# A graph-attention layer and a two-expert feed-forward in one kernel: the last groups' routing moved in between the first ten expert tiles

## The chip, the cores and the metric

The program runs on one core of a Trainium2 chip. The metric is the device time of one execution in microseconds (us). The core has five engines, each with its own instruction queue that it works off in order: TensorE (PE, with its weight loads as PEld), VectorE (DVE), ScalarE (ACT), GpSimd (POOL) and SyncE (SP). They wait for one another through semaphores.

## The reference

`x` is 128 graphs of 128 nodes with 128 features, `adj` an integer matrix for each graph.

```python
h = layernorm(x)
e_k = leaky_relu(einsum('bid,bjd->bij', h * a_k, h), 0.2)      # k = 0..3
alpha = where(adj == 1, e0, NEG_INF); ... where(adj == 4, e3, alpha)
x = x + softmax(alpha) @ h

h = layernorm(x)
probs = softmax(h @ gate_w + gate_b)                            # 16 experts
top_probs, top_idx = top_k(probs, 2), divided by their sum      # the gates
y_e = (silu(h @ w1[e]) * (h @ w2[e])) @ w3[e]                   # 128 -> 256 -> 128
x = x + sum of the two chosen experts' y_e, each times its gate
```

There are 128 x 128 = 16384 tokens; each goes to two of the sixteen experts. Everything is float32.

## The kernel before

**Attention and routing, in steps.** The 128 graphs are cut into 32 groups (G) of four. A step `s` runs from -1 to G + 5; in one step each engine does its part of several groups, each part a fixed number of steps behind the loading (`on(lag)` is true where group `s - lag` exists). For a group g: the layer norm's statistics (VectorE L786 on) and its reciprocal root by a power (GpSimd L552); h and its transpose; the four score products into `psS` (TensorE L1012, with the penalties of absent edges added at L1016; called S(g) here); the largest of the four (VectorE L776, `select` in the new code); leaky ReLU, row maximum, exponential (ScalarE L636); the transposed weights and the weighted sums (TensorE L1024, L1040); the new rows x + attention (VectorE L842) with their statistics (L748); the router's logits (TensorE L1071, `gates(g)`); scaling and bias, the two best experts (VectorE L866, L870). For each pair j of groups: a one-hot of the choices (L878), the count of earlier tokens of each expert by matmuls (TensorE L1055 to L1061, `places_taken(j)`), the two gates (ScalarE L620 takes the exponential of the gap between the two logits; VectorE L819 to L834, `route(j)`, makes gate and places; GpSimd L562, `second_gate(j)`, the other gate). Then GpSimd sends each group's rows to their places in a list in DRAM, four indirect DMAs a group (L569, `send(g)`).

**The expert tiles.** A tile is 256 rows of the list with one expert (whole), or with two of 128 rows. There are 72 tiles in each of two passes: the first with every token's first choice, the second with its second one. For tile j TensorE multiplies by w1 and w2 (L1124), transposes tile j + 1 (L1138) and multiplies tile j - 1 by w3 (L1148). ScalarE does the silu (L667) and copies the transpose (L671). VectorE multiplies silu and the other half (L964, `hid`), normalizes tile j + 2 (L969) and adds the result of tile j - 1 times its gate (L977, `y`). GpSimd scatters tile j - 1 by two indirect DMAs (L581 in the first pass, L593 in the second). SyncE loads a tile's rows (L435) and copies its expert's weights (L425) into one of twelve slots (S); tile j + 12 is loaded when both scatters of tile j have landed (`s_z`).

**What the tiles wait for at their start.** An expert's list grows from a fixed end, so tiles that are sure to be full can start before all groups are routed. The counts after the first 26 groups (EARLY) give the words of the first 36 tiles: TensorE counts (L1050), VectorE makes the list (`early_list`, L750 on, in step G + 2), TensorE transposes it (L1044) and VectorE copies it to `etable_i` (L896), where SyncE reads it. The words of all other tiles and the padding rows need the full counts: TensorE L1079, VectorE L902 and `lists` (between tiles), the paddings on ScalarE's queue (L676).

The order on each engine is that of the code: `steps(step)` writes the steps out, then `tiles(...)` the tiles: the first ones one by one, with `between(j)` called after tile j, then a loop. Today every engine writes out all of the steps G to G + 5, in which ever fewer groups are left, and the tiles follow on it.

Of the kernel before, what the change touches and what calls it, by code (L numbers as in the profile page):

```python
# [3 lines left out]


def gnn_then_moe(nc: bass.Bass, x, adj, a0, a1, a2, a3, gate_w, gate_b, w1, w2, w3, out):
# [46 lines left out]
    LAST = 5  # L53

# [23 lines left out]
    with ctx:  # L78
# [6 lines left out]
        def sem(name):  # L85
# [8 lines left out]
        late = sb("late", [P, max((3 * K + 6) * C, S * 2 * UP)])  # L94
        hTa = late[:, (2 * K + 6) * C:(3 * K + 6) * C].rearrange("p (k c) -> p k c", k=K), \
            late[:, 0:K * C].rearrange("p (k c) -> p k c", k=K)
        score = late[:, K * C:(K + 1) * C]
        prob = late[:, (K + 1) * C:(K + 3) * C].rearrange("p (q c) -> p q c", q=2)
        adjt = late[:, (K + 3) * C:(K + 5) * C].bitcast(i32).rearrange("p (q c) -> p q c", q=2)
        adjb = late[:, (K + 5) * C:(K + 6) * C].bitcast(bf16)[:, 0:C]  # L100
        pen = late[:, (K + 6) * C:(2 * K + 6) * C].bitcast(bf16).rearrange("p (q k c) -> p q k c", q=2, k=K)
# [4 lines left out]
        norm = sb("norm", [P, 2, 2, T, 2])  # L106
        minus_half = sb("minus_half", [P, 2, T])
# [104 lines left out]
        psX = [bank[0], bank[1]]  # L212
        psY = [bank[2], bank[3]]
# [48 lines left out]
        s_e2 = sem("s_e2")  # L262
        s_den = sem("s_den")
# [32 lines left out]
        CONSTS = 10  # L296
# [21 lines left out]
        LAST_LAG = 6  # L318
# [4 lines left out]

        def to_send(s):

            if s < G + 2:
                return range(max(s - 7, 0), max(s - 6, 0))
            return {G + 2: range(0), G + 3: range(G - 5, G - 3), G + 4: range(G - 3, G - 2)}.get(s, range(G - 2, G))
# [39 lines left out]
        def _(sp):  # L368
# [97 lines left out]
            for u in range(S):  # L466
                load_whole(0, early_word(0, u), u)
# [31 lines left out]
        def _(pool):  # L499
# [3 lines left out]
            nc.gpsimd.memset(before[:, :], 0.0).then_inc(s_const, 1)  # L503
            nc.gpsimd.memset(zeroE[:, :], 0.0).then_inc(s_const, 1)
# [24 lines left out]

            def step(s, on):  # L530
                if on(5):
                    g = s - 5
                    wait(pool, s_scat[g % SB], g // SB * (T * 16))
                    pool.wait_ge(s_sh, s + 1)
                    nc.gpsimd.tensor_copy(stage_v(g % SB)[:, :, DEST].bitcast(i32), dest[:, ds(g * T, T)]
                                          ).then_inc(s_dest, 1)
                    nc.gpsimd.tensor_copy(stage_v(g % SB)[:, :, RSTD:SHIFT + 1], norm[:, (s + 1) % 2, 1, :, :]
                                          ).then_inc(s_dest, 1)
                if s < G + 4:
                    ln, b = norms(s), s % 2  # L540
                    wait(pool, s_st1, min(s + 2, G))
                    wait(pool, s_st2, s - 3)
                    nc.gpsimd.tensor_scalar(veps[:, b, ln, :], stats[:, b, ln, :, 2], 1.0 / D, EPS, ALU.mult, ALU.add
                                            ).then_inc(s_ve, 1)
                    wait(pool, s_sh, s + 1)
                    nc.gpsimd.tensor_scalar(negmean[:, ln, :], stats[:, b, ln, :, 1], -1.0, None, ALU.mult
                                            ).then_inc(s_neg, 1)
                    pool.wait_ge(s_ve, s + 2)
                    wait(pool, s_h, min(s, G))
                    wait(pool, s_scaled, s - 5)  # L550
                    wait(pool, s_dest, 2 * (s - 6) + 2)
                    nc.gpsimd.tensor_tensor(norm[:, b, ln, :, 0], veps[:, b, ln, :], minus_half[:, ln, :],  # L552
                                            ALU.pow).then_inc(s_rs, 1)
                    pool.wait_ge(s_rs, s + 2)
                    pool.wait_ge(s_neg, s + 2)
                    nc.gpsimd.tensor_tensor(norm[:, b, ln, :, 1], negmean[:, ln, :], norm[:, b, ln, :, 0], ALU.mult  # L556
                                            ).then_inc(s_sh, 1)
                if pair(s, 6) is not None:
                    j = pair(s, 6)
                    grp = stage_pair(j)  # L560
                    pool.wait_ge(s_g1, j + 1)
                    nc.gpsimd.tensor_tensor(grp[:, :, G1], e2[:, j % 2, :], grp[:, :, G0], ALU.mult  # L562
                                            ).then_inc(s_g2, 1)
                for g in to_send(s):
                    pool.wait_ge(s_dest, 2 * g + 2)
                    pool.wait_ge(s_slot, g // 2 + 1)
                    pool.wait_ge(s_g2, g // 2 + 1)
                    for t in range(T):
                        pool.indirect_dma_start(  # L569
                            first_list[:, :], bass.IndirectOffsetOnAxis(ap=slot[:, g % SB, t:t + 1], axis=0),  # L570
                            stage_v(g % SB)[:, t, :], None).then_inc(s_scat[g % SB], 16)

            steps(step)

            def first_out(n, u, on):
                if on(-1):
# [622 lines left out]
```

## Time and profile before

| | |
|---|---|
| median of 3 runs | 767.38 us (766.31 to 767.93) |
| the profiled execution | 766.94 us, its span 764.7 us |
| mean granted clock of TensorE | 0.978 |
| PE busy | 689.2 us (90% of the span) |
| DVE, ACT, POOL busy | 517.8, 385.3, 531.6 us |

The profile's second part cuts the span into 40 slices of 19.1 us:

```profile
PE   4788888888888889679999999999999999999991
DVE  3889999999999999766655665655444444444441
ACT  5888888888888885233333333333333333333330
POOL 4245887788778787677777777767676676666663
PEclk9999999999999999679999999999999999999997
```

Each digit is the busy share in tenths; PEclk is the clock granted to TensorE, in tenths of 2.4 GHz. The steps fill slices 0 to 15, the tiles slices 17 to 38. In slices 16 and 17 the grant is below full.

### The profile page before, as it was taken

Reading aid. Unit: us, or ns where it says so; the run is one execution under the profiler, and the core shown is the slowest. Engines: PE = TensorE matmul, PEld = TensorE weight load, DVE = VectorE, ACT = ScalarE, POOL = GpSimd, SP = SyncE. Lnnn points to the kernel's source line nnn. Section 1 sums busy time; section 2 is a strip of 40 time slices with the busy share of each in tenths; the row PEclk is TensorE's granted clock in tenths of the full one; section 3 lists DMA queues with packets and bytes.
Section 4 is the critical chain, followed back from the end, with each engine's and each line's share of the span. In section 5 each row is a group of like instructions: output and inputs, shape, how many; then the busy total and the mean of one; then the engine's idle time right before and its main releaser. Section 6 shows DMA issues by size and latency. Waiting matters only on the chain.

```text
span 764.7 us, 17656 instructions
## 1 busy us (share of the span) xinstructions
PE 689.2 (90%) x4422; PEld 563.3 (74%) x4423; DVE 517.8 (68%) x1770; ACT 385.3 (50%) x947; POOL 531.6 (70%) x668
## 2 busy tenths in 40 slices
PE   4788888888888889679999999999999999999991
PEld 2455555555555556569999999999898999999991
DVE  3889999999999999766655665655444444444441
ACT  5888888888888885233333333333333333333330
POOL 4245887788778787677777777767676676666663
PEclk9999999999999999679999999999999999999997
DMA  6233444443322211087989987675798777777730
GB/s 179 63 97 112 126 125 129 128 135 91 93 88 86 85 46 34 20 251 190 295 282 310 294 260 242 219 251 169 236 307 262 239 243 226 235 232 248 227 112 0
DMA packets 127460, 133.26 MB, mean 174 GB/s; under 512 B 16362, under 2 KB 98545, under 8 KB 127378
## 3 DMA queue, kind: packets, MB, share of 16 engines
q1 hardware_dynamic: 107008, 94.66, 41.0%
q0 software_dynamic: 15616, 34.38, 13.4%
q10 hardware_dynamic: 4754, 3.25, 1.5%
q8 instruction: 36, 0.59, 0.3%
q14 instruction: 46, 0.38, 0.1%
HBM read 52.28 MB, written 41.19 MB: 122 GB/s over the span
## 4 chain that ended last, share of the span: by engine, by line
PE 53%; ACT 21%; issue 13%; POOL 9%; DVE 1%; DMA 0%; POOLq 0%; ACTq 0%; DVEq 0%
PE psS L1124 25%; PE bank L1148 13%; ACT late L628 8%; POOL out_dram L593 8%; ACT late L636 5%; PE bank L1040 5%; ACT h L645 4%; PE bank L1071 3%; PE bank L1138 3%; ACT probT L653 2%; PE bank L995 2%; PE bank L1059 1%; POOL first_list L569 1%; PE psS L1012 0%; DMA X<-in_x_dram 0%
## 5 line engine op out<-in xcount | busy, mean ns | idle before, releaser
L1124 PE MATMUL psS<-xT,late 128*128 128x256 f32 (+1 forms) x1280 | 246.5, 340 | 2.1 <-ACT xT L671 1.5
L964 DVE TENSOR_TENSOR hid<-silu,psS 128x512 f32<-128x512 f32 x144 | 99.1, 688 | 169.6 <-PE psS L1124 164.7
L1124 PEld LDWEIGHTS psS<-xT,late 128*128 128x128 f32 x1280 | 199.3, 192 | 18.8 <-issue 1.8
L593 POOL DMA_INDIRECT out_dram<-xin x144 | 141.6, 984 | 67.4 <-issue 60.0
L667 ACT ACTIVATE silu<-psS 128x512 f32<-128x512 f32 x144 | 86.0, 597 | 200.8 <-PE psS L1124 196.7
L581 POOL DMA_INDIRECT second_list<-xin x144 | 143.4, 996 | 52.4 <-issue 47.8
L569 POOL DMA_INDIRECT first_list<-stage,slot x128 | 133.6, 1044 | 50.1 <-issue 37.1
L1148 PE MATMUL bank<-wts,hid 128*128 (+1 forms) x1152 | 152.5, 275 | 0.7 <-issue 0.7
L1148 PEld LDWEIGHTS bank<-wts,hid 128*128 128x128 f32 x1152 | 140.0, 192 | 1.3 <-issue 1.3
L1012 PE MATMUL psS<-late,hT 128*128 128x512 f32 x256 | 117.5, 602 | 2.8 <-ACT late L628 2.8
L977 DVE SCALAR_TENSOR_TENSOR xin<-bank,xin 128x128 f32<-128x128 f32 x288 | 87.4, 345 | 29.1 <-PE bank L1148 28.2
L671 ACT ACTIVATE xT<-bank 128x256 f32<-128x256 f32 x144 | 55.5, 385 | 76.7 <-PE bank L1138 75.2
L1012 PEld LDWEIGHTS psS<-late,hT 128*128 128x128 f32 x256 | 46.8, 193 | 49.1 <-issue 46.2
L776 DVE TENSOR_REDUCE late<-psS 128x512 f32<-128x2048 f32 x32 | 73.0, 2280 | 7.8 <-PE psS L1016 7.7
L628 ACT ACTIVATE late<-bank,acol 128x512 f32<-128x512 f32 x128 | 77.4, 694 | 0.0
L1040 PE MATMUL bank<-h,probT 128*128 128x128 f32 x256 | 38.0, 293 | 28.4 <-ACT probT L653 28.4
L552 POOL TENSOR_TENSOR norm<-veps,minus_half 128x8 f32<-128x8 f32 (+1 forms) x37 | 61.6, 1665 | 0.0
L1040 PEld LDWEIGHTS bank<-h,probT 128*128 128x128 f32 x256 | 31.8, 195 | 36.0 <-ACT probT L653 36.0
L1138 PE MATMUL bank<-ident,xin 128*128 128x128 f32 x288 | 55.3, 274 | 1.0 <-DVE xin L969 1.0
L645 ACT ACTIVATE h<-X,norm 128x128 f32<-128x128 f32 x128 | 52.9, 499 | 2.3 <-POOL norm L556 2.3
L636 ACT ACTIVATE late<-late,negmax 128x128 f32<-128x128 f32 x128 | 50.1, 417 | 5.5 <-DVE negmax L807 5.5
L1138 PEld LDWEIGHTS bank<-ident,xin 128*128 128x128 f32 x288 | 39.3, 142 | 10.7 <-DVE xin L969 1.1
(154 smaller groups left out, 807.6 us busy)
## 6 DMA issues: line engine op xcount, KB each, us to landing
late<-wts SPq DMA_DIRECT2D x160, 256.0 KB, 3.2
xin<-second_list SPq DMA_DIRECT2D x48, 262.0 KB
X<-in_x_dram SPq DMA_DIRECT2D x32, 256.0 KB, 2.9
late<-in_adj_dram SPq DMA_DIRECT2D x32, 256.0 KB, 3.6
xin<-first_list SPq DMA_DIRECT2D x48, 134.0 KB
xin<-second_list SPq DMA_DIRECT2D x48, 131.0 KB
wts<-in_L_ffn_w_dram SPq DMA_DIRECT2D x48, 128.0 KB
xin<-first_list SPq DMA_DIRECT2D x48, 67.0 KB
```

Of the source, the lines that this page charges most:

```text
L569: pool.indirect_dma_start(first_list[:, :], bass.IndirectOffsetOnAxis(ap=slot[:, g % SB, t:t + 1], axis=0), stage_v(g % SB)[:, t, :], None ...
L581: pool.indirect_dma_start(second_list[:, :], bass.IndirectOffsetOnAxis(ap=xin[:, u, k, SLOT1:SLOT1 + 1].bitcast(i32), axis=0), xin[:, u, k ...
L593: pool.indirect_dma_start(out_rows[:, :], bass.IndirectOffsetOnAxis(ap=xin[:, u, k, DEST:DEST + 1].bitcast(i32), axis=0), xin[:, u, k, 0:D ...
L628: last = nc.scalar.activation(hTa[s % 2][:, k, :], psT[:, :], ACT.Copy, scale=acol[:, k:k + 1])
L636: last = nc.scalar.activation(prob[:, p, c], prob[:, p, c], ACT.Exp, bias=negmax[:, p, t:t + 1], accum_out=rowsum[:, p, t:t + 1])
L964: v.tensor_tensor(hid[:, w, :], silu[:, w, :], psU[w], ALU.mult).then_inc(s_hid[u % TURNS], 1)
L977: last = v.scalar_tensor_tensor(at, psY[1 - w][:, t * D:(t + 1) * D], xin[:, k, t, GATE[r]:GATE[r] + 1], at, ALU.mult, ALU.add)
L1012: mm(psS[:, t, :], hT[:, g % 2, t * D:(t + 1) * D], hTa[g % 2][:, :, t * D:(t + 1) * D], start=True, stop=False)
L1040: last = mm(psO[:, c], probT[:, c], h[:, g % HB, c], start=True, stop=True)
L1124: last = mm(out[:, c * W2 + rows.start:c * W2 + rows.stop], at[:, half * H + c * P:half * H + (c + 1) * P], xT[:, w, rows], start=True, st ...
L1138: last = nc.tensor.transpose(psX[1 - w][:, t * P:(t + 1) * P], xin[:, k, t, ROW:ROW2], ident[:, :])
L1148: last = mm(psY[1 - w][:, t * D:(t + 1) * D], hid[:, 1 - w, at:at + P], wts[:, ds(e[t] * EW + (UP + c * D), D)], start=(c == 0), stop=(c = ...
```

## The change

The steps now end at s = G (LAST_LAG 1 instead of 6). What was in the steps after that is written out by hand on each engine: some of it directly behind the steps, the rest by a `last_groups(j)` that is called after expert tile j, up to tile 9. The parts themselves become functions of the group (their bodies are those of the steps before, with the same waits unless shown).

- `early_list` goes from step G + 2 to the beginning of step G on VectorE, `early_words` (the copy to `etable_i`) into the same step. The count behind it is taken on TensorE in `gates(27)`, into `psL` instead of `psT`, and the list waits for `gates(27)`.
- The exponential of the last two pairs (14 and 15) goes from ScalarE to GpSimd, as a power of e (`ratio`).
- `lists` starts at tile 10, the paddings at tile 17 with two a tile, the table at tiles 20 and 23.
- The attention's buffers in `late` move behind the first three tiles' weights (FREE), so that SyncE loads three tiles before it waits for the last transposed weights (`s_probTp`).
- The tiles' transposes use the two halves of one PSUM bank (`psX`), their results the banks `psO` and `psE`, as `psL` is still used by the routing.

```diff
-        LAST_LAG = 6
+        LAST_LAG = 1
...
-        psX = [bank[0], bank[1]]
-        psY = [bank[2], bank[3]]
+        psX = [psT[:, 0:W2], psT[:, W2:2 * W2]]
+        psY = [psO, psE]
...  SyncE
             for u in range(S):
+                if u == FREE:
+                    sp.wait_ge(s_probTp, G)
                 load_whole(0, early_word(0, u), u)
...  GpSimd
+            nc.gpsimd.memset(euler[:, :], math.e).then_inc(s_const, 1)
...
+            def ratio(j):
+                pool.wait_ge(s_gap, j + 1)
+                wait(pool, s_g2, j - 1)
+                nc.gpsimd.tensor_tensor(e2[:, j % 2, :], euler[:, :], gap[:, j % 2, :], ALU.pow).then_inc(s_e2p, 1)
+
             steps(step)
+            places_and_norms(G - 4)
+            norms_of(G + 1)
+            second_gate(G // 2 - 3)
+            send(G - 6)
+            places_and_norms(G - 3)
+            norms_of(G + 2)
+            send(G - 5)
+            places_and_norms(G - 2)
+            norms_of(G + 3)
+            places_and_norms(G - 1)
+
+            def last_groups(j):
+                if j == 0:
+                    ratio(G // 2 - 2)
+                if j == 3:
+                    second_gate(G // 2 - 2)
+                    send(G - 4)
+                if j == 4:
+                    send(G - 3)
+                if j == 5:
+                    ratio(G // 2 - 1)
+                if j == 8:
+                    second_gate(G // 2 - 1)
+                    send(G - 2)
+                if j == 9:
+                    send(G - 1)
...
-            tiles(pool, first_out, 0, 0)
+            tiles(pool, first_out, 0, 0, 1, last_groups)
...  ScalarE
             steps(step)
+            ratio(G // 2 - 3)
+            turned_rows(G - 3)
+            weights(G - 1)
+            turned_weights(G - 1)
...
+                if j == -1:
+                    turned_rows(G - 2)
+                if j == 1:
+                    turned_rows(G - 1)
...
+                for e in range(2 * (j - PADS), 2 * (j - PADS) + 2):
...  VectorE
             def early_list():
                 dve.wait_ge(s_ecount, 1)
-                link(v.tensor_copy(ecount_i[:, :], psT[:, 0:E]))
+                dve.wait_ge(s_L, EARLY + 2)
+                link(v.tensor_copy(ecount_i[:, :], psL[:, AT + T2 * TOP * E:AT + T2 * TOP * E + E]))
...
+            def route(j):
+                q, grp = j % 2, stage_pair(j)
+                if j < G // 2 - 2:
+                    dve.wait_ge(s_e2, j + 1)
+                else:
+                    dve.wait_ge(s_e2p, j + 1 - (G // 2 - 2))
...
             def step(s, on):
                 if s == 0:
                     constants()
+                if s == G:
+                    early_list()
                 if on(2):
+                    select(s - 2)
...
+                    second_stats(s - 3)
+                if s == G:
+                    early_words()
                 if on(5):
+                    top(s - 5)
                 if pair(s, 5) is not None:
+                    choices(pair(s, 5))
...
             steps(step)
+            select(G - 1)
+            inverse_sums(G - 2)
+            leaky(G - 1)
+            scale(G - 4)
+            negative_max(G - 1)
+            logits(G - 4)
+            new_rows(G - 2)
+            second_stats(G - 2)
+            route(G // 2 - 3)
+            top(G - 4)
+
+            def last_groups(j):
+                if j == -2:
+                    inverse_sums(G - 1)
+                    new_rows(G - 1)
+                    second_stats(G - 1)
+                if j == -1:
+                    scale(G - 3)
+                    logits(G - 3)
+                    top(G - 3)
+                if j == 0:
+                    choices(G // 2 - 2)
+                if j == 1:
+                    scale(G - 2)
+                    logits(G - 2)
+                if j == 2:
+                    route(G // 2 - 2)
+                if j == 3:
+                    top(G - 2)
+                if j == 4:
+                    scale(G - 1)
+                    logits(G - 1)
+                    top(G - 1)
+                if j == 5:
+                    choices(G // 2 - 1)
+                if j == 7:
+                    route(G // 2 - 1)
+                if j == LISTS - 1:
+                    dve.wait_ge(s_count, 1)
...
+                if j >= LISTS:
+                    lists(j - LISTS - 2)
...  TensorE, in step, behind the score products
+                if s == G:
+                    pe.wait_ge(s_etab, 1)
+                    mm(psT[0:1, P:2 * P], etable[:, 0:1], ident[:, :], start=True, stop=True).then_inc(s_etabT, 1)
...  in gates(g), behind its waits
+                if g + 5 == EARLY + 6:
+                    pe.wait_ge(s_before, EARLY // 2)
+                    at = AT + T2 * TOP * E
+                    mm(psL[:, at:at + E], ones[:, :], before[:, 0:E], start=True, stop=True).then_inc(s_ecount, 1)
...
             steps(step)
+            turn_new_rows(G - 3)
+            turn_weights(G - 1)
+            weighted_sums(G - 1)
+            turn_new_rows(G - 2)
+
+            def last_groups(j):
+                if j == -1:
+                    gates(G - 3)
+                if j == 0:
+                    turn_new_rows(G - 1)
+                if j == 1:
+                    places_taken(G // 2 - 2)
+                    gates(G - 2)
+                    pe.wait_ge(s_x1T, G)
+                if j == 3:
+                    gates(G - 1)
+                if j == 6:
+                    places_taken(G // 2 - 1)
+                if j == LISTS - 2:
+                    pe.wait_ge(s_before, G // 2)
+                    pe.wait_ge(s_hit, G // 2)
+                    mm(psL[:, 0:TOP * E], ones[:, :], before[:, :], start=True, stop=True).then_inc(s_count, 1)
```

## Rows read from the trace of the kernel before

**Rows 1.** Busy time by stretch: span, each engine's busy us, granted clock, DMA share, GB/s.
```profile
core 0: us, PE busy (x) PEld busy (x) DVE busy (x) ACT busy (x) POOL busy (x), PEclk, DMA share, GB/s
306.00:331.60 25.60, 14.72 (x77) 11.95 (x76) 19.46 (x126) 4.77 (x16) 16.61 (x31) 0.59 0.24 75
335.70:540.00 204.30, 203.96 (x1472) 191.66 (x1473) 124.89 (x373) 69.36 (x141) 149.69 (x152) 1.00 0.78 249
```

**Rows 2.** Instructions in order of time, TensorE: start, us, line, count, idle before.
```profile
297.05 0.96 PE L1071 MATMUL bank<-gwc,x1T 128*128 128x16 f32 x8
297.86 3.68 PE L1012 MATMUL psS<-late,hT 128*128 128x512 f32 x8
301.38 1.03 PE L1016 MATMUL psS<-late,identb 128*128 128x512 bf16 x4
...
310.69 2.08 PE L1040 MATMUL bank<-h,probT 128*128 128x128 f32 x8 [0.25 <-ACT probT L653]
...
331.60 3.38 PE L1124 MATMUL psS<-xT,late 128*128 128x256 f32 x8 [0.47 <-ACT xT L671]
...
335.67 1.99 PE L1124 MATMUL psS<-xT,late 128*128 128x256 f32 x8 [0.47 <-ACT xT L671]
...
358.57 1.89 PE L1124 MATMUL psS<-xT,late 128*128 128x256 f32 x8
```

**Rows 3.** Instructions in order of time, VectorE, steps 32 to 35.
```profile
295.10 2.27 DVE L776 TENSOR_REDUCE late<-psS 128x512 f32<-128x2048 f32 x1
...
298.92 1.12 DVE L842 SCALAR_TENSOR_TENSOR stage<-bank,rinv,X 128x128 f32<-128x128 f32 x4
...
300.75 0.39 DVE L866 MAX8 best<-logit 128x8 f32<-128x16 f32 x4
...
302.92 2.28 DVE L776 TENSOR_REDUCE late<-psS 128x512 f32<-128x2048 f32 x1
...
307.65 0.20 DVE L829 RECIPROCAL stage<-den 128x8 f32<-128x8 f32 x1
...
318.71 0.16 DVE L752 CAST ecount_i<-bank 128x16 int32<-128x16 f32 x1
...
321.36 0.22 DVE L801 TENSOR_TENSOR scaled<-bank,norm 128x64 f32<-128x64 f32 x1
```

**Rows 4.** Busy time by stretch, around the fall and return of the clock.
```profile
306.00:308.00 2.00, 0.24 (x3) 0.14 (x2) 1.72 (x9) 0.87 (x5) 1.75 (x7) 1.00 0.10 34
308.00:310.00 2.00, 0.63 (x6) 0.66 (x7) 1.97 (x9) 0.78 (x5) 1.18 (x3) 1.00 0.00 0
310.00:312.00 2.00, 1.75 (x11) 1.51 (x9) 1.07 (x14) 1.09 (x2) 1.39 (x3) 0.64 0.13 43
...
334.00:336.00 2.00, 1.53 (x8) 1.08 (x7) 0.92 (x3) 0.69 (x2) 1.70 (x2) 0.89 0.87 265
```

**Rows 5.** Instructions in order of time, GpSimd.
```profile
280.77 2.11 POOL L552 TENSOR_TENSOR norm<-veps,minus_half 128x8 f32<-128x8 f32 x1
...
307.99 0.22 POOL L562 TENSOR_TENSOR stage<-e,stage 128x8 f32<-128x8 f32 x1
...
313.95 0.20 POOL L535 COPY stage<-dest 128x4 int32<-128x4 int32 x1
...
316.34 0.19 POOL L535 COPY stage<-dest 128x4 int32<-128x4 int32 x1
...
322.55 0.21 POOL L562 TENSOR_TENSOR stage<-e,stage 128x8 f32<-128x8 f32 x1 [3.96 <-DVE stage L829]
...
328.51 0.96 POOL L569 DMA_INDIRECT first_list<-stage,slot  x1 [0.30 <-issue]
...
351.43 0.99 POOL L581 DMA_INDIRECT second_list<-xin  x1 [0.30 <-issue]
```

**Rows 6.** SyncE's issues in order of time; then page part 6: KB, us to landing.
```profile
354.82 0.39 SPq L435 DMA_DIRECT2D xin<-first_list  x1
...
366.16 0.39 SPq L435 DMA_DIRECT2D xin<-first_list  x1
...
late<-wts SPq DMA_DIRECT2D x160, 256.0 KB, 3.2
```

More of the change, by code:

```diff
@@ L539, in step @@
[L539 to L557, printed above, removed]
@@ new lines, in new_rows @@
+            def new_rows(g):
+                dve.wait_ge(s_O, g + 1)
+                dve.wait_ge(s_rinv, g + 1)
+                wait(dve, s_scat[g % SB], g // SB * (T * 16))
+                for t in range(T):
+                    last = v.scalar_tensor_tensor(stage_v(g % SB)[:, t, 0:D], psO[:, t * D:(t + 1) * D],
+                                                  rinv[:, g % 2, t:t + 1], X[:, g % XQ, t * D:(t + 1) * D],
+                                                  ALU.mult, ALU.add)
+                last.then_inc(s_x1, 1)
@@ new lines, in penalties, with second_stats @@
+            def penalties(g):
+                dve.wait_ge(s_adjb, g + 1)
+                wait(dve, s_S, g - 1)
+                for k in range(K):
+                    last = v.tensor_scalar(pen[:, g % 2, k, :], adjb, float(k + 1), NEG_INF / SLOPE,
+                                           ALU.not_equal, ALU.mult)
+                last.then_inc(s_pen, 1)
+            def second_stats(g):
+                dve.wait_ge(s_x1, g + 1)
+                wait(dve, s_sh, g + 4)
+                for t in range(0, T, 2):
+                    last = two_stats(g % 2, 1, t, stage_v(g % SB)[:, t:t + 2, 0:D].rearrange("p t d -> p d t"))
+                last.then_inc(s_st2, 1)
@@ new lines, in top @@
+            def top(g):
+                h0 = g % 2
+                dve.wait_ge(s_logit, g + 1)
+                wait(dve, s_oh, g // 2)
+                for t in range(T):
+                    last = v.max(best[:, h0 * T + t, :], logit[:, t, :])
+                last.then_inc(s_best, 1)
+                dve.wait_ge(s_best, g + 1)
+                for t in range(T):
+                    last = v.max_index(bestix[:, h0 * T + t, :], best[:, h0 * T + t, :], logit[:, t, :])
+                last.then_inc(s_bestix, 1)
@@ new lines, in weighted_sums, with places_taken @@
+            def weighted_sums(g):
+                pe.wait_ge(s_probT, g + 1)
+                for t in range(T):
+                    c = slice(t * D, (t + 1) * D)
+                    last = mm(psO[:, c], probT[:, c], h[:, g % HB, c], start=True, stop=True)
+                last.then_inc(s_O, 1)
+            def places_taken(j):
+                pe.wait_ge(s_oh, j + 1)
+                wait(pe, s_before, j)
+                wait(pe, s_hit, j)
+                LE = TOP * E
+                at = psL[:, AT:AT + T2 * LE].rearrange("p (t e) -> p t e", e=LE)
+                oh = onehot[:, j % 2, :, :]
+                mm(at, unit[:, :], base[:, :].unsqueeze(1).to_broadcast([P, T2, LE]), start=True, stop=False)
+                mm(at, lower[:, :], oh, start=False, stop=False)
+                for t in range(T2 - 1):
+                    n = T2 - 1 - t
+                    mm(at[:, t + 1:, :], ones[:, :], oh[:, t:t + 1, :].to_broadcast([P, n, LE]),
+                       start=False, stop=False)
+                mm(at, ones[:, :], before[:, :].unsqueeze(1).to_broadcast([P, T2, LE]), start=False, stop=True
+                   ).then_inc(s_cum, 1)
@@ new lines, in gates @@
+            def gates(g):
+                pe.wait_ge(s_x1T, g + 1)
+                pe.wait_ge(s_gwc, 1)
+                wait(pe, s_scaled, g)
+                wait(pe, s_hit, max(g - 1, 0) // 2)
+                if g + 5 == EARLY + 6:
+                    pe.wait_ge(s_before, EARLY // 2)
+                    at = AT + T2 * TOP * E
+                    mm(psL[:, at:at + E], ones[:, :], before[:, 0:E], start=True, stop=True).then_inc(s_ecount, 1)
+                for t in range(T):
+                    c = (g % 2 * T + t) * E
+                    last = mm(psL[:, c:c + E], x1T[:, t * D:(t + 1) * D], gwc[:, :], start=True, stop=True)
+                last.then_inc(s_L, 1)
```

425 lines of the change are left out of this document (196 added, 229 removed).

## The prediction

> **What bounds the kernel now.** I read the busy time by stretch first [rows 1]. Three stages follow one another: the attention steps (to 306 us), a stretch in which the steps run empty (306 to 331.6), and 144 expert tiles (from 331.6). In the tiles TensorE is busy 203.96 of 204.30 us, so the tiles last as long as TensorE needs. Between two tile starts lie 2.84 us (358.57 is tile 9: 335.67 for tile 1, 2.95 for that one and 7 times 2.84) [rows 2]. In the stretch between, TensorE is busy 14.72 of 25.60 us at a mean granted clock of 0.59. That stretch is what the change attacks, and whatever is won or lost up to the moment when TensorE flows again is carried to the end unaltered. So I compare one clock time: the start of tile 9, now 358.57, because the last group's routing is written out ahead of it. I then read the order of time on VectorE [rows 3], the granted clock [rows 4] and GpSimd's and SyncE's queues [rows 5, 6].
>
> **Part 1: the early list moves up, on VectorE.** In step 32 VectorE turns to `select(30)` at 295.10 [rows 3]. Now `early_list` stands ahead of it, and it waits for `gates(27)`, TensorE's L1071 at 297.05, which ends at 298.01 [rows 2]. So VectorE waits 2.9 us, then does the list, 318.71 to 321.36 = 2.65 us. `select(30)` starts at 300.7, 5.6 us late. Queued behind it: the rest of step 32, and on TensorE S(31) (L1012, 297.86), which needs `select(30)` done; that takes 2.3 us (295.10), so S(31) starts at 303.0. TensorE thus idles 5 us (298.0 to 303.0), where today it has no gap.
>
> S(31) takes 4.5 us at full clock (297.86, and its last four matmuls at 301.38 with 1.03) [rows 2]. What is its clock? In the trace TensorE does 0.24 us of work between 306 and 308 and 0.63 between 308 and 310, and the grant is 0.64 in the next 2 us (it falls from 2.4 to 1.2 GHz); it is back at 0.89 in 334 to 336, in the third to fifth us after work had resumed at 331.6 without a break [rows 2, 4]. If S(31) is treated likewise, its first 3 to 4 us run at half clock and it loses 1.5 to 2 us. The ends are 0 (no drop) and 4.5 (all of it slow); I take 1.9. The Trainium skill, TensorE: Matmul & The Clock Gate, "What's actually happening", says that the throttled state is the default and activity releases it. By that rule alone S(31) starts slow after its gap; a reading by the last busy stretch would leave it at full clock, and the forecast below would be 1.9 us lower. The trace has one such fall and leans to the rule.
>
> `early_words` needs the transposed list, which TensorE makes after S(31): 303.0 + 4.5 + 1.9 + 0.4 (estimate) = 309.8, against 306.4 when VectorE gets there (300.7 plus 295.10 to 300.75). Then copy, `top`, `choices`: 0.3 + 2.2 (300.75 to 302.92) [rows 3]. Step 32 ends at 312.3 instead of 302.92.
>
> **Part 2: GpSimd is stopped by it.** `second_gate(13)` waits for the reciprocal in `route(13)`. Today this is 307.65, 4.7 us after the end of step 32 [rows 3], and GpSimd takes it up at 307.99 without a wait [rows 5]. In the new order `new_rows(30)` and `second_stats(30)` come ahead of `route(13)`: 1.8 us more (298.92 to 300.75). So 312.3 + 4.7 + 1.8 + 0.1 = 318.9. GpSimd, done with `norms_of(33)` at about 308.7 (`second_stats(29)` is through at 306.4, and this work takes up to 2.4: 313.95 to 316.34), stands 10 us. Today it stands 3.96 us later on, at 322.55; that wait goes.
>
> **Part 3: GpSimd's queue up to `ratio(15)`, which VectorE waits for.** GpSimd now carries six groups of sends, two powers and the tiles' scatters in one fixed order. One indirect DMA of a send costs 0.96 us and a gap of 0.30 (328.51), together 1.27 by the starts; one of a tile 0.99 + 0.30 = 1.29 (351.43), so a tile's two 2.58 [rows 5]. From 318.9 on:
> gate and `send(26)` 5.95 (307.99 to 313.95); places and norms of 29 and 30 2.4 (313.95 to 316.34); `send(27)` 5.1; places and norms again 2.4 and the last places 0.3; `ratio(14)` 1.9; tiles 0 to 2 7.7; gate and `send(28)` 5.95; tile 3 2.6; `send(29)` 5.1; tile 4 2.6; `ratio(15)` 1.9. Sum 43.9.
> The power on 128x8 is not in the trace as a ratio; its nearest row is the norm's power of the same shape, 2.11 us (280.77) [rows 5], and others of this line go down to the 1.04 of 128x4; I take 1.9, ends 1.04 and 2.2, for both together minus 1.7 to plus 0.6. All of these find their input ready: the rows of tiles 0 to 4 are finished on VectorE long before.
> So `ratio(15)` ends at 318.9 + 43.9 = 362.8. VectorE then needs 0.6 to `before` (den, hit, before), TensorE 0.3 for the count, which stands ahead of tile 9 in its queue: tile 9 starts at 363.7. The wait of `route(15)` blocks VectorE's `hid(8)` as well, and TensorE can do nothing but tile 8 without it.
>
> **Part 4: would TensorE be there?** In the trace `select(31)` at 302.92 leads to the last weighted sums (L1040) at 310.69: 7.8 us [rows 2, 3]. From 312.3 that is 320.1. Then come these sums, a turning of rows, tile 0's transposes and `gates(29)`: between 2.5 and 5 us, by L1071's 0.96 and S(31)'s pace at full clock and L1040's 2.08 at half (I take 4). Tile 0 starts at about 324, 7.6 us ahead of 331.60. Its loads are no limit: the words are there at 310 and three loads don't wait for more. To tile 9 it takes 4.1 (first tile, 331.60 to 335.67) + 8 times 2.84 + the written-out work on TensorE: two gates 0.8 each (297.05 to 297.86), two `places_taken` (estimate from L1071: the same) and a turning of 0.5, 3.7 in all + 0.9 for the wait on `turned_rows(31)`, which itself waits for `gates(30)`. That is 355.4. So TensorE would be there 8 us before the count may start, and GpSimd decides. In the stop of about 8 us the clock falls, and as with tile 0 today the first tile costs 4.1 instead of 2.84: 1.2 more.
>
> **Parts at nothing.** VectorE's pieces between tiles are 0.3 to 1.5 us; it is busy 124.89 of 204.30 us [rows 1], which leaves 1.1 of each 2.84; without this cover a piece would cost its excess, under 0.5. Two paddings a tile instead of one on ScalarE, ten tiles later: busy 69.36 of 204.30; SyncE needs the table only for tile 36, some 75 us after tile 9. If that cover went, tile 36 would wait. The turned tiles' new PSUM halves and one more memset at the start: no queue is longer where it counts.
>
> **The sum.** Tile 9: 363.7 + 1.2 - 358.57 = 6.3 us later, and nothing behind it changes. The profiled execution took 766.94 (span 764.7 and 2.2 around it), 0.4 under the median of the three runs shown (767.38). 766.94 + 6.3 = 773.2. Bounds: S(31) at full clock minus 1.9, all at half plus 2.5; the powers minus 1.7 to plus 0.6; the restart 0 instead of 1.2: from 768.4 to 776.3.
>
> **Rivals.**
> 1. *GpSimd's wait is not last* (faster). Were `ratio(15)` ready when VectorE comes to it, tile 9 would start at 355.4, 3.2 us early: 763.7; with S(31) and the first tile at full clock some 5 us less, 758. The point from which it decides: `ratio(15)` must end by about 354, nine us earlier than summed. For it: TensorE's own part of the drain does get shorter by 7.6 us. Against: every indirect DMA in the trace takes its 1.27 us, and GpSimd's order is fixed.
> 2. *The ring of twelve slots* (about the same, or slower by less). After `ratio(15)` come tiles 5 to 7, gate and `send(30)`, tile 8, `send(31)`: 7.7 + 5.95 + 2.6 + 5.1 = 21.4, so tile 9's second scatter starts at 362.8 + 21.4 + 1.3 = 385.5. Today SyncE reloads a slot 3.4 us after this (351.43 to 354.82, tile 12) to 7.0 (tile 15: 366.16, six scatters of 1.29 after 351.43 being 359.2) [rows 5, 6]; with 0.8 to the weights' copy (estimate) and 3.2 until it landed, tile 21 starts at 392.9 to 396.5. Today: 358.57 + 12 times 2.84 = 392.65. So even without the stop at tile 8 it would be 0.3 to 3.9 us late: 767.2 to 770.8. In the forecast tile 21 comes at 399, 2.5 us behind that bound: hidden there.
> 3. *Worse*: TensorE at half clock through the whole of steps 32 and 33, or scatters, loads and doubled paddings colliding after tile 9: 9 to 14 us late, 776 to 781. For it: the mean grant of 0.59 over 306 to 331.6 today [rows 1].
> 4. *The early words come no earlier*, so that the change doesn't do what it says: by the steps above they are there at 310, and today the list itself ends at 321.36 [rows 3]; no chance.
>
> **How the numbers follow.** Forecast 0.68, own range 768.4 to 776.3. Rival 1 0.17; rival 2 0.07 (0.05 of it within 0.2%, or 1.5 us, which is about what a measurement of this kernel can tell from no change); rival 3 0.08. Faster 0.17, same 0.05, slower 0.78. The range takes in the forecast, rival 2 and nearly all of rival 3: 766 to 780.
>
> **What would show it.** VectorE: a wait of about 3 us ahead of the early list on TensorE, `select(30)` near 300.7. TensorE: a gap of 5 us ahead of S(31). GpSimd: about 10 us idle before `second_gate(13)`, then none until tile 5. TensorE and VectorE: a stop of some 8 us around tile 8 that ends with `ratio(15)`. I am wrong if tile 9 starts before 358.6, or if the tiles after it stop again.

## The result, and the profile after

The changed kernel takes 776.97 us (median, 775.8 to 778.1) against 767.35 us (766.31 to 767.93) of the kernel before: a ratio of 1.0127 with a 95% interval of 1.0113 to 1.014. It is 9.6 us slower. The profiled execution took 775.73 us with a span of 774.0 us, 9.3 us more span than before.

The first view is the busy time by stretch, over the two stretches of [rows 1].

```profile
core 0: us, PE busy (x) PEld busy (x) DVE busy (x) ACT busy (x) POOL busy (x), PEclk, DMA share, GB/s
306.00:331.60 25.60, 21.19 (x117) 16.81 (x116) 18.27 (x85) 8.24 (x20) 11.57 (x19) 0.79 0.51 159
335.70:540.00 204.30, 195.06 (x1370) 181.01 (x1369) 123.18 (x402) 63.04 (x132) 146.29 (x151) 0.97 0.73 233
```

The change does what it says: in the stretch that ran empty TensorE is now busy 21.19 us instead of 14.72, and the granted clock is 0.79 instead of 0.59. But the stretch of the tiles, which TensorE filled (203.96 of 204.30 us in [rows 1]), has lost 9 us of work. TensorE in order of time shows where; the lines that answer to [rows 2] are S(31) at 302.77, tile 0 at 323.83, tile 9 at 362.80 and tile 10 at 368.19.

```profile
296.67 1.04 PE L1218 MATMUL bank<-gwc,x1T 128*128 128x16 f32 x8
302.77 5.49 PE L1148 MATMUL psS<-late,hT 128*128 128x512 f32 x8 [5.05 <-DVE late L835]
...
323.83 3.49 PE L1288 MATMUL psS<-xT,late 128*128 128x256 f32 x8
...
362.65 0.21 PE L1243 MATMUL bank<-before,ones 128*128 128x32 bf16 x1 [7.49 <-DVE before L887]
362.80 3.75 PE L1288 MATMUL psS<-xT,late 128*128 128x256 f32 x8
366.35 0.63 PE L1302 MATMUL bank<-ident,xin 128*128 128x128 f32 x2
366.77 1.58 PE L1312 MATMUL bank<-wts,hid 128*128 x8
368.19 1.89 PE L1288 MATMUL psS<-xT,late 128*128 128x256 f32 x8
```

Two stops are new, 5.05 us ahead of S(31) and 7.49 us ahead of the count that stands before tile 9 ("the stop at tile 8" in what follows). Each names VectorE, and each is followed by slow matmuls (5.49 us for eight that took 3.68 in [rows 2]; 3.75, which is half the pace, for a tile's eight that took 1.89). The granted clock by stretch, to be held against [rows 4], shows the same:

```profile
298.00:300.00 2.00, 0.00 (x0) 0.00 (x0) 1.76 (x12) 0.00 (x0) 1.38 (x3) 0.90 0.00 0
300.00:302.00 2.00, 0.00 (x0) 0.00 (x0) 1.93 (x4) 0.00 (x0) 1.69 (x2) 0.50 0.10 34
...
304.00:306.00 2.00, 2.00 (x3) 0.77 (x3) 1.97 (x8) 1.65 (x8) 0.98 (x3) 0.50 0.18 60
306.00:308.00 2.00, 2.00 (x5) 0.73 (x4) 0.03 (x1) 0.00 (x0) 1.65 (x4) 0.89 0.00 0
...
363.00:366.00 3.00, 3.00 (x8) 2.34 (x9) 1.68 (x6) 0.60 (x1) 2.14 (x3) 0.50 0.72 223
366.00:368.00 2.00, 2.00 (x11) 1.80 (x10) 1.20 (x3) 0.38 (x1) 1.64 (x2) 0.53 0.37 134
```

VectorE in order of time explains the first stop; the lines answer to [rows 3].

```profile
297.82 0.17 DVE L815 CAST ecount_i<-bank 128x16 int32<-128x16 f32 x1 [3.04 <-PE bank L1218]
...
300.34 2.28 DVE L835 TENSOR_REDUCE late<-psS 128x512 f32<-128x2048 f32 x1
...
309.47 0.28 DVE L952 CAST etable_i<-bank 1x128 int32<-1x128 f32 x1 [3.44 <-PE bank L1157]
...
311.84 2.28 DVE L835 TENSOR_REDUCE late<-psS 128x512 f32<-128x2048 f32 x1
...
317.94 0.20 DVE L891 RECIPROCAL stage<-den 128x8 f32<-128x8 f32 x1
```

The early list waits 3.04 us for `gates(27)` (L1218, with the count just ahead of it), works until `select(30)` at 300.34, and the early words wait again, 3.44 us, for the transposed list that TensorE can make only behind S(31). `route(13)` has its reciprocal at 318.1 instead of 307.9, and GpSimd, in order of time (to be held against [rows 5]), stands until then:

```profile
318.22 0.21 POOL L566 TENSOR_TENSOR stage<-e,stage 128x8 f32<-128x8 f32 x1 [10.21 <-DVE stage L891]
...
334.55 1.64 POOL L590 TENSOR_TENSOR e<-euler,gap 128x8 f32<-128x8 f32 x1
...
360.26 1.70 POOL L590 TENSOR_TENSOR e<-euler,gap 128x8 f32<-128x8 f32 x1
```

The last of these lines is `ratio(15)`; when it ends, at 361.96, VectorE goes on, and after that TensorE. The waits between 298 and 450 us, in the columns engine, tile and line, releaser, total, times and longest, show the wait on `ratio(15)` (`den`), and something that the prediction does not have: ScalarE's silu is late on "issue", and VectorE's `hid` is late on silu.

```profile
ACT silu L724 <- issue: 23.8, 10, 2.8
...
DVE hid L1100 <- ACT silu L724: 20.5, 14, 2.4
...
DVE den L881 <- POOL e L590: 9.0, 1, 9.0
```

The table has the starts of some tiles on TensorE, for both kernels and for those of the experiments (read from the traces, us). Starts and spans are those of one profiled execution, the medians those of all of a kernel's runs: the profiled execution is the slowest one of ratio_first, both and pads_single (`both` 774.08 us) and the fastest one of list_later and ratio_spread.

| kernel | tile 0 | 9 | 10 | 18 | 20 | 25 | 36 | span | median |
|---|---|---|---|---|---|---|---|---|---|
| before | 331.6 | 358.6 | 361.4 | 384.4 | 390.0 | 404.2 | 435.5 | 764.7 | 767.35 |
| changed | 323.8 | 362.8 | 368.2 | 390.9 | 397.0 | 413.3 | 446.4 | 774.0 | 776.97 |
| list_later | 317.1 | 356.3 | 361.6 | 384.3 | 390.4 | 406.4 | 439.3 | 766.9 | 771.22 |
| ratio_first | 324.6 | 356.2 | 359.1 | 381.9 | 391.1 | 415.5 | 449.8 | 777.7 | 778.71 |
| pads_later | 324.8 | 363.9 | 369.4 | 392.2 | 398.3 | 414.4 | 445.9 | 775.2 | 777.01 |
| both | 318.4 | 349.7 | 352.6 | 375.3 | 384.4 | 409.7 | 444.3 | 772.1 | 770.02 |
| pads_single | 325.0 | 364.0 | 369.7 | 392.4 | 398.1 | 412.3 | 443.5 | 771.3 | 771.87 |
| list_single | 317.8 | 356.7 | 362.2 | 385.0 | 390.6 | 404.9 | 436.1 | 763.7 | 765.19 |
| ratio_spread | 324.4 | 355.6 | 358.5 | 381.2 | 387.4 | 403.5 | 439.7 | 766.1 | 769.22 |
| all_spread | 318.4 | 350.0 | 352.9 | 375.7 | 381.4 | 395.6 | 428.6 | 757.7 | 759.80 |

In the changed kernel tile 9 starts 4.2 us late, tile 10 6.8 us, tile 18 6.5 us and tile 36 10.9 us: 4.4 us are lost from tile 18 to tile 36 (4.2 from tile 10 on), where nothing stops for long. At the last scatter it is 10.7 us (764.29 against 753.56); what follows the last scatter took 9.7 us instead of 11.1, and so the span is 9.3 us longer. These 9.7 us are no chance of one run: they come again, at 9.65 to 9.75, in the six kernels below that keep the sends packed, and are 7.9 in the two that spread them. No run shows why.

### The profile page after: what moved, and what is told of

Same layout as the page of the kernel before. It is cut to its first block, busy times and chain, and to the rows that moved or that the text cites. A ratio compares the mean times of both kernels' runs of the same rounds, so it can differ in the third digit from the quotient of the medians.

```text
span 774.0 us, 17652 instructions
## 1 busy us (share of the span) xinstructions
PE 692.0 (89%) x4422; PEld 564.2 (73%) x4423; DVE 517.8 (67%) x1770; ACT 383.1 (49%) x945; POOL 529.4 (68%) x671
## 4 chain that ended last, share of the span: by engine, by line
PE 52%; ACT 21%; issue 14%; POOL 9%; DVE 2%; DMA 1%; POOLq 0%; SPq 0%; ACTq 0%; DVEq 0%
PE psS L1288 24%; PE bank L1312 12%; ACT late L695 8%; POOL out_dram L638 6%; ACT late L666 6%; PE bank L1188 4%; ACT h L704 4%; PE bank L1302 3%; PE bank L1218 3%; ACT probT L673 2%; PE bank L1131 2%; POOL first_list L573 2%; PE psS L1148 1%; POOL second_list L626 1%; PE bank L1202 1%
## 5 line engine op out<-in xcount | busy, mean ns | idle before, releaser
L1288 PE MATMUL psS<-xT,late 128*128 128x256 f32 (+1 forms) x1280 | 249.2, 342 | 3.8 <-issue 1.9
L638 POOL DMA_INDIRECT out_dram<-xin x144 | 139.8, 971 | 68.9 <-issue 63.2
L626 POOL DMA_INDIRECT second_list<-xin x144 | 140.8, 978 | 56.0 <-issue 51.5
L1148 PE MATMUL psS<-late,hT 128*128 128x512 f32 x256 | 119.2, 609 | 7.9 <-DVE late L835 5.1
L1302 PE MATMUL bank<-ident,xin 128*128 128x128 f32 x288 | 55.5, 275 | 0.0
```

Of the source, the lines that this page charges most:

```text
L626: pool.indirect_dma_start(second_list[:, :], bass.IndirectOffsetOnAxis(ap=xin[:, u, k, SLOT1:SLOT1 + 1].bitcast(i32), axis=0), xin[:, u, k ...
L638: pool.indirect_dma_start(out_rows[:, :], bass.IndirectOffsetOnAxis(ap=xin[:, u, k, DEST:DEST + 1].bitcast(i32), axis=0), xin[:, u, k, 0:D ...
L1148: mm(psS[:, t, :], hT[:, g % 2, t * D:(t + 1) * D], hTa[g % 2][:, :, t * D:(t + 1) * D], start=True, stop=False)
L1288: last = mm(out[:, c * W2 + rows.start:c * W2 + rows.stop], at[:, half * H + c * P:half * H + (c + 1) * P], xT[:, w, rows], start=True, st ...
L1302: last = nc.tensor.transpose(psX[1 - w][:, t * P:(t + 1) * P], xin[:, k, t, ROW:ROW2], ident[:, :])
```

## Experiments

The theory after this reading: (1) the early list's place in step 32 costs what it holds up on VectorE and TensorE; (2) `ratio(15)`, late in GpSimd's queue, makes the stop at tile 8; (3) something between tiles 18 and 36, paddings or transfers, costs 4 us. The rivals: GpSimd's queue costs the same whatever its order, by way of the ring of twelve slots; and the DMA traffic, not ScalarE, widens the tiles. Runs that were compared shared their runs of the kernel before: 767.02 us for the first four, 766.82 us for the last four. Ratios are to these.

**The early list later.** VectorE makes the list behind the statistics of group 29 and copies the words behind the choices; TensorE transposes the list behind the weighted sums.

```diff
-                if s == G:
-                    early_list()
...
                 if on(3):
                     second_stats(s - 3)
                 if s == G:
-                    early_words()
+                    early_list()
...
                     choices(pair(s, 5))
+                if s == G:
+                    early_words()
...
-                if s == G:
-                    pe.wait_ge(s_etab, 1)
-                    mm(psT[0:1, P:2 * P], etable[:, 0:1], ident[:, :], start=True, stop=True).then_inc(s_etabT, 1)
...
                 if on(2):
                     weighted_sums(s - 2)
+                if s == G:
+                    pe.wait_ge(s_etab, 1)
+                    mm(psT[0:1, P:2 * P], etable[:, 0:1], ident[:, :], start=True, stop=True).then_inc(s_etabT, 1)
```

> The changed kernel with the early list behind second_stats(29) on VectorE in the same step, its transposition behind the weighted sums on TensorE and its copy behind the choices. Theory (the list's wait at the head of VectorE's queue delays S(31) and with it GpSimd): no wait of 3 us, no gap of 5 us before S(31), GpSimd takes up second_gate(13) near 312.4 (307.65 of the kernel before + the list's 2.65 + the copy 0.3 + the 1.8 of new_rows and second_stats) instead of 318.2; all behind it moves up by 5.8 us, tile 10 starts near 362.4 instead of 368.2, and the time is about 771.2. Rival (GpSimd's backlog after tile 9 and the slots decide, whatever happens before): GpSimd starts its backlog 5.8 us earlier too, so it moves with it, 771 to 773. Rival (the place of the list costs nothing, TensorE's stop at tile 8 hides it): 777.

Measured: 771.22 us (768.86 to 773.79), ratio 1.0057 (1.0038 to 1.0076): 5.8 us less than the changed kernel, as expected. TensorE in order of time, for the rows of the changed kernel above, and VectorE's copy of the words:

```profile
297.67 3.68 PE L1148 MATMUL psS<-late,hT 128*128 128x512 f32 x8
...
317.08 1.97 PE L1288 MATMUL psS<-xT,late 128*128 128x256 f32 x8
```

```profile
305.23 0.27 DVE L952 CAST etable_i<-bank 1x128 int32<-1x128 f32 x1
```

S(31) runs without a gap at full clock, and tile 0 starts 6.7 us earlier still. The words stand later in the order, but they do not come later: VectorE copies them at 305.23 us, and at 309.47 in the changed kernel. The list's place at the head of step 32 gained nothing. The stop ahead of tile 9 stays, and tile 10 starts at 361.6, level with the kernel before.

**ratio(15) first.** On GpSimd it moves from tile 5 to tile 3, ahead of `second_gate(14)`.

```diff
                 if j == 3:
+                    ratio(G // 2 - 1)
                     second_gate(G // 2 - 2)
                     send(G - 4)
...
-                if j == 5:
-                    ratio(G // 2 - 1)
```

> The changed kernel with ratio(15) ahead of second_gate(14) and send(28) in GpSimd's queue instead of behind tile 4. Theory (the stop at tile 8 is GpSimd's ratio(15) being late): the stop of 7.5 us and the slow restart go, tile 10 starts near 355 instead of 368.2. If the stop were all, the time would be about 764. With the ring of twelve slots behind it (GpSimd's work up to tile 9's scatter is the same, 384.7 for its second one, and 3.4 to 7 us to the reload, then 4 us): tile 21 not before 392.1 to 395.7 instead of 400.1, so 4.4 to 8 us faster than the changed kernel, 769 to 772.5. Rival (the stop is not caused by the order of GpSimd's queue): 777.

Measured: 778.71 us (777.13 to 779.77), ratio 1.0144 (1.0127 to 1.016): not faster, where the theory had 769 to 772.5. The rival's 777 is near, but not its reason: the stop at tile 8 is gone (tile 9 at 356.2), and the time comes back at tiles 20 to 25. Three views of the place: GpSimd, SyncE's queue and TensorE in order of time.

```profile
389.71 0.99 POOL L625 DMA_INDIRECT second_list<-xin  x1 [0.30 <-issue]
```

```profile
393.43 0.38 SPq L436 DMA_DIRECT2D xin<-first_list  x1
394.17 0.49 SPq L426 DMA_DIRECT2D late<-wts  x1
```

```profile
384.79 1.97 PE L1287 MATMUL psS<-xT,late 128*128 128x256 f32 x8
391.06 3.02 PE L1287 MATMUL psS<-xT,late 128*128 128x256 f32 x8
396.62 0.56 PE L1301 MATMUL bank<-ident,xin 128*128 128x128 f32 x2 [2.54 <-DVE xin L1104]
398.95 2.49 PE L1287 MATMUL psS<-xT,late 128*128 128x256 f32 x8
```

Tile 9's second scatter starts at 389.71 behind two groups' sends, SyncE reloads the slot from 393.43, TensorE waits 2.54 us for the rows of tile 21, which uses it, and that tile starts at 398.95, 7.9 us after tile 20. This is rival 2 of the prediction, larger than it was sized there. So the 7.49 us stop ahead of tile 9 was not a price that could simply be taken away: the ring stood behind it.

**The second list's paddings later** (from tile 37 on, still two a tile).

```diff
-                    if E <= e < 2 * E:
-                        pad(1, second_list, ROW2, e - E)
+                for e in range(2 * (j - 37), 2 * (j - 37) + 2):
+                    if 0 <= e < E:
+                        pad(1, second_list, ROW2, e)
```

> The changed kernel with the second list's sixteen paddings behind tile 36 (two a tile) instead of from tile 25 on. Between tile 18 and tile 36 the changed kernel loses 4.3 us to the one before, about half of it from tile 25 on. Theory (two paddings a tile crowd the loads): the 2.3 us lost from tile 25 on go, about 774.7. Rival (the reloads are late because GpSimd's scatters are late): no change, 777.

Measured: 777.01 us (776.82 to 780.21), ratio 1.0142 (1.0118 to 1.0165): no change. Read by the time alone this speaks against the paddings. The table says otherwise: from tile 18 to tile 36 the changed kernel takes 55.5 us, the kernel before 51.1 and this one 53.7; from tile 36 to 48 it takes 36.0 where both others take 34.6. The wide tiles moved with the paddings, and the price was paid in another place.

**The early list later and ratio(15) first, and on VectorE `route(13)` ahead of the new rows of group 30:**

```diff
+            route(G // 2 - 3)
             new_rows(G - 2)
             second_stats(G - 2)
-            route(G // 2 - 3)
```

> list_later and ratio_first together, and route(13) ahead of new_rows(30) as in the kernel before. Theory: GpSimd takes up second_gate(13) near 310.6, 7.6 us earlier than in the changed kernel, and nothing stops TensorE at tile 8; then the ring decides: tile 9's second scatter near 377, tile 21 not before 384.5 to 388 against 392.65 in the kernel before, so 759 to 763, and up to 4 us more if the crowding of loads from tile 19 on stays. Rival (GpSimd simply has too much work among the first tiles for the change to pay in any order): 767 or more.

Measured: 770.02 us (768.75 to 774.08), ratio 1.004 (1.0028 to 1.0052), a miss. Tile 9 starts at 349.7, 9 us ahead of the kernel before, and at tile 25 all of it is gone (409.7 against 404.2): the ring again, as VectorE waits 17.7 us for loaded rows between 350 and 420 us. The time alone would also fit the rival (767 or more in any order); the spread sends below decide between them.

**One padding a tile.** ScalarE's timeline in the changed kernel (start, us, engine; ACTq is its queue's DMA issues) shows what the two paddings do to it:

```profile
399.62 0.38 ACT L728 ACTIVATE xT<-bank 128x256 f32<-128x256 f32 x1
400.83 1.39 ACTq L733 DMA_DIRECT2D first_list<-padding  x2
402.32 0.60 ACT L724 ACTIVATE silu<-psS 128x512 f32<-128x512 f32 x1 [2.32 <-issue]
402.81 0.38 ACT L728 ACTIVATE xT<-bank 128x256 f32<-128x256 f32 x1
403.49 2.27 ACTq L733 DMA_DIRECT2D first_list<-padding  x2
405.87 0.60 ACT L724 ACTIVATE silu<-psS 128x512 f32<-128x512 f32 x1 [2.68 <-issue]
```

The kernel before, with one a tile, has the same engine so:

```profile
390.21 0.34 ACTq L676 DMA_DIRECT2D first_list<-padding  x1
391.16 0.60 ACT L667 ACTIVATE silu<-psS 128x512 f32<-128x512 f32 x1 [1.37 <-PE psS L1124]
```

A pair takes 1.4 to 2.3 us from the start of the first issue to the end of the second, a single issue 0.34 to 0.39. Counted from the end of xT to the end of the last issue, so with whatever stands ahead of each issue, the 16 pairs take 1.3 to 2.7 us (mean 2.1) and 19 single ones of the kernel before (384 to 450 us) 0.6 to 1.3 (mean 0.86). In a tile of 2.84 us silu and xT leave ScalarE 1.86 us, and the pair with what comes ahead of it is longer: between the end of xT at 400.00 and the end of the pair at 402.22 lie 2.22 us. So silu waits on "issue" instead of on TensorE. The edit gives each tile one padding, the first list in tiles 15 to 30 and the second in 31 to 46:

```diff
-    PADS = LISTS + 7
+    PADS = LISTS + 5
...
-                for e in range(2 * (j - PADS), 2 * (j - PADS) + 2):
-                    if 0 <= e < E:
-                        pad(0, first_list, ROW, e)
-                    if E <= e < 2 * E:
-                        pad(1, second_list, ROW2, e - E)
+                if 0 <= j - PADS < E:
+                    pad(0, first_list, ROW, j - PADS)
+                if E <= j - PADS < 2 * E:
+                    pad(1, second_list, ROW2, j - PADS - E)
```

> The changed kernel with one padding a tile instead of two (first list in turns 15 to 30, second list in turns 31 to 46). In the changed kernel's trace a pair of padding issues holds ScalarE's queue for 1.4 to 2.3 us of a tile of 2.84 us in which silu and xT take another 0.98, and from tile 18 to tile 36 the tiles lie 0.24 us wider than before; a single issue took 0.34 us in the kernel before. Theory A (ScalarE's queue is the bound of these tiles): the 4.2 us come back, 772 to 773.5 us, tile 36 some 4 us earlier. Theory B (the widening is DMA traffic, or the ring of twelve slots behind GpSimd): nothing comes back, 776 to 778 us. If the later paddings hold up the load of tile 36, a stop ahead of tile 36 shows and part of the gain is lost.

Measured: 771.87 us (771.39 to 773.38), ratio 1.0066 (1.0053 to 1.0079), 5 us less than the changed kernel. From tile 18 to tile 36 it takes 51.1 us, to the tenth what the kernel before takes. ScalarE's waits between 385 and 450 us, in the changed kernel:

```profile
ACT silu L724 <- issue: 21.9, 9, 2.8
ACT silu L724 <- PE psS L1288: 20.1, 12, 2.2
```

and with one padding a tile, where the wait on "issue" is gone:

```profile
ACT silu L724 <- PE psS L1287: 32.3, 23, 1.7
```

The tiles' own loads and scatters are the same in both kernels, but fewer paddings are written in this stretch, so the bytes alone would not decide. The waits do: between 385 and 450 us no engine of the changed kernel waits for a DMA. So it was not the traffic that widened these tiles.

**The list later and one padding a tile.**

> The early list made behind the statistics of group 29, its words behind the selection of group 31 (771.2 us by itself), and one padding a tile besides. Theory A (the two prices, the selection of group 31 and the doubled paddings, add): 771.2 - 4.2 = 767.0 us (766 to 768.5), level with the kernel before. Theory B (paddings are not the price): 771 us again. The stop at tile 8 stays in both (9 us).

Measured: 765.19 us (764.84 to 772.35), ratio 0.9987 (0.9971 to 1.0003), level with the kernel before. (The words stand ahead of `select(31)`, as in list_later, and not behind it as the expectation says.) By the medians the paddings are worth 6.0 us here (771.22 to 765.19), by the profiled spans 3.2; list_later's own runs spread over 4.9 us, so neither is sharp. From tile 18 to tile 36 list_later takes 55.0 us and this kernel 51.1.

**ratio(15) first, the sends spread.** The groups' scatters are put between more tiles, with GpSimd's first two turns written out:

```diff
                 if j == 3:
+                    ratio(G // 2 - 1)
                     second_gate(G // 2 - 2)
                     send(G - 4)
-                if j == 4:
-                    send(G - 3)
-                if j == 5:
-                    ratio(G // 2 - 1)
                 if j == 8:
+                    send(G - 3)
+                if j == 14:
                     second_gate(G // 2 - 1)
                     send(G - 2)
-                if j == 9:
+                if j == 20:
                     send(G - 1)
```

> The changed kernel with ratio(15) ahead of second_gate(14) on GpSimd, as in the run that gave 778.7 us, but with the four groups' scatters spread: group 28 behind tile 2's scatters, 29 behind tile 7's, 30 behind tile 13's, 31 behind tile 19's. Theory A (with the stop at tile 8 gone, GpSimd's queue and the ring of twelve slots set the stops at tiles 20 to 24, where 12 us were lost): scatters of tiles 8 to 12 come 5 to 10 us earlier, the stop at 20 to 24 goes and at most 4 us are lost at tiles 32 to 36: 767 to 771 us. Theory B (the stop there is DMA traffic or the early loads, not GpSimd's order): 777 to 780 us as before the spreading.

Measured: 769.22 us (767.99 to 769.66), ratio 1.0032 (1.002 to 1.0044), 9.5 us less than with the sends packed. (Some 1.8 us of that lie behind the last scatter, 7.9 us for 9.75, by the two profiles.) GpSimd does the same work; only its order is another. VectorE's wait for loaded rows between 375 and 420 us, with the sends packed (ratio_first):

```profile
DVE xin L1104 <- DMA xin<-first_list: 16.7, 6, 5.7
```

and spread:

```profile
DVE hid L1099 <- ACT silu L723: 12.8, 9, 1.8
DVE xin L1104 <- DMA xin<-first_list: 3.6, 3, 1.5
```

The ring's wait falls from 16.7 to 3.6 us, and what now comes first is silu, late by the paddings that this kernel still issues in pairs.

**All of it together.** The list later, `route(13)` first, `ratio(15)` behind tile 3, the sends of groups 28 to 31 behind tiles 3, 7, 13 and 19, one padding a tile.

> All together: early list later, route(13) ahead of the new rows of group 30, ratio(15) behind tile 3's scatters, scatters of groups 28, 29, 30 and 31 behind tiles 3, 7, 13 and 19, one padding a tile. By the sum of the separate prices (both 770.0 us; paddings 3.7 us of it; the stops at tiles 20 to 24 10 to 14 us of it, of which GpSimd's whole queue takes back up to 4 at tiles 32 to 36): 758 to 764 us, under the kernel before. If spreading does not help, 766 us.

Measured: 759.80 us (757.47 to 760.6), ratio 0.9899 (0.9884 to 0.9914): 7.0 us faster than the kernel before and 1% under it. Tile 36 starts at 428.6, 6.9 us ahead of the kernel before; that this equals the gain is chance. At the last scatter the lead is 3.7 us (749.83 against 753.56): tiles 36 to 48 take 36.4 us for 34.6, with VectorE waiting for loaded rows again. The other 3.3 us lie behind the last scatter (7.9 us for 11.1), for which no run shows the reason. Tile 32 still waits a little, too (4.0 us after tile 31).

## Why the prediction was right, and where it was not

The direction, the place of the first loss and most of its terms held. The time measured, 776.97 us, lies in the range (766 to 780) and 3.8 us above the number, 0.7 us above the likeliest case's own bounds. It came so near partly by luck: 5.5 us of errors one way (the restart and the paddings) met 2.5 us the other way (tile 9 and the end).

- *Part 1.* The wait of the early list was 3.04 us for 2.9, `select(30)` started at 300.34 for 300.7, S(31) at 302.77 for 303.0 after a gap of 5.05 for 5. S(31) took 5.49 us instead of 3.68: 1.8 lost for the 1.9 taken. The granted clock was 0.50 from 300 to 306 and back at 0.89 in 306 to 308, 3 to 5 us after work resumed at 302.77. The trace agrees here with the Trainium skill, TensorE: Matmul & The Clock Gate, "What's actually happening", by which the throttled state is the default and activity releases it. By the other reading that was weighed the 1.8 would not have been there. The early words came at 309.47 for 309.8 and step 32 ended at 311.84 for 312.3. list_later shows that these are a price: it took 5.8 us off.
- *Part 2.* GpSimd took up `second_gate(13)` at 318.22 for 318.9 after 10.21 us idle for 10.
- *Part 3.* From there to the end of `ratio(15)` it took 43.7 us (318.22 to 361.96) for 43.9. The two powers, which no row of before showed, took 1.64 and 1.70 us for 1.9. Tile 9 started at 362.80 for 363.7.
- *Part 4.* Tile 0 at 323.83 for 324, the stop 7.49 us for 8. The restart was mis-sized: tile 10 follows tile 9 after 5.39 us, 2.55 more than 2.84, where 1.2 was taken. The 1.2 came from tile 0 of the kernel before, a first tile without a tile before it. Here the transposes (0.63 us for 0.38) and tile 8's last product (1.58 for 1.06) were slow as well.
- *"Nothing behind it changes", "two paddings a tile at nothing".* This is the step that failed. The tiles behind did not stop again, but from tile 18 to 36 each was 0.24 us wider, 4.4 us in all (55.5 for 51.1), and pads_single took it back (51.1). ScalarE's busy share (69.36 of 204.30 us in [rows 1]) was named as the cover, but DMA issues on its queue are not counted as busy, and the room that counts is that of one tile, 1.86 us.

Of the profiled span's 9.3 us: 6.3 forecast, 0.9 less at tile 9, 1.35 more at the restart, 4.2 more from tile 10 to tile 36 (the paddings), 0.2 less up to the last scatter and 1.4 less behind it.

Rival 2 was sized too small, though the forecast did not hang on it: in the changed kernel the ring was hidden, as the prediction said. Its price without the stop was put at 767.2 to 770.8 us, and ratio_first took 778.71, some 3 us of it by the paddings (34.3 us from tile 25 to 36 for 31.3). Tile 9's second scatter came at 389.71 for 385.5, among other things because `ratio(15)`, moved up, stands there 3.26 us waiting for its input; from the weights' issue to tile 21 it took 4.8 us (394.17 to 398.95) for the estimated 3.2, and what TensorE waited for were the rows; and TensorE waited for the rows of tiles 20, 23 and 24 too (2.37, 1.54 and 1.46 us), where the prediction had priced tile 21 alone. Tile 25 started 11.3 us behind the kernel before.

The measured time lies in rival 3's band as well (776 to 781, at 8%). Its "doubled paddings" are the 4.4 us, but they collided with no scatter or load: they filled ScalarE's queue. Its other half, TensorE slow through steps 32 and 33, came only in the part that the forecast had (1.8 us).

What stays open: what fills the time ahead of each padding issue, when the issue itself takes 0.34 us. In the code a register load of its place stands there, whose time no row shows. Open too is what sets the 7.9, 9.7 or 11.1 us behind the last scatter. The all_spread kernel still has a stop of 4.49 us on TensorE ahead of the last transposed weights, at 311.86; that wasn't tried.

## What to carry to other kernels

When work of a drained stage is laid between tiles, price each in-order queue by the room of one tile, its DMA issues and register loads included, not by the engine's busy share. Behind a stop that goes, look for the next bound in full: a queue that feeds a ring of slots delays every slot behind it, and the order of the same work there was worth 9.5 us. A producer should be placed by when its result is first needed; here "as early as possible" cost 5.8 us, because it waited at the head of a queue that others needed.

## What was not expected of the hardware

On ScalarE's queue two padding issues in a row took 1.4 to 2.3 us, from the start of the first to the end of the second, a single one 0.34 to 0.39 us. That the granted clock falls in a stop of TensorE was expected (it read 0.50 behind both), and so was the 1.8 us that the work behind the 5.05 us stop lost. The price behind the 7.49 us stop was not: 2.55 us, where the first tile of the kernel before had lost 1.2.
